# Moving the nine weight-load issues on GpSimd behind its two bias subtractions

## The diff under test

The loop that issues the weight loads on GpSimd moves from the start of the program to behind the two subtractions. The loads, their order among themselves, their semaphores and who waits for them stay the same.

```diff
     TE, VE, SE, SY, GP = nc.tensor, nc.vector, nc.scalar, nc.sync, nc.gpsimd
     pVQ = [pV, pO]
 
-    wmap = [(gatew_sb, gatew_d, "lg"), (left_sb, left_d, "lg"),
-            (wq_sb, wq_d, "qk"), (wk_sb, wk_d, "qk"), (wv_sb, wv_d, "v"),
-            (wg_sb, wg_d, "g"), (wlin_sb, wlin_d, "ow"), (wo_sb, wo_d, "ow")]
-    w_tot = {g: 0 for g in s_wg}
-    for dst, srcd, grp in wmap:
-        kk = srcd.shape[0]
-        GP.dma_start(dst[:, :].rearrange("p (k c) -> p k c", k=kk),
-                     srcd.rearrange("k p c -> p k c")).then_inc(s_wg[grp], 16)
-        w_tot[grp] += 16
-    GP.dma_start(right_sb[:, :], right_d[:, :]).then_inc(s_wg["ow"], 16)
-    w_tot["ow"] += 16
-
     def dma_xc(c):
...
     GP.tensor_tensor(blin_lo_t[:, :], crow_s[0:1, 0:D], blin_hl[0:1, :], ALU.subtract)
     g_bl = s_gp.inc(GP.tensor_tensor(wgb_lo_t[:, :], crow_s[0:1, D : D + FH], wgb_hl[0:1, :],
                                      ALU.subtract))
+    wmap = [(gatew_sb, gatew_d, "lg"), (left_sb, left_d, "lg"),
+            (wq_sb, wq_d, "qk"), (wk_sb, wk_d, "qk"), (wv_sb, wv_d, "v"),
+            (wg_sb, wg_d, "g"), (wlin_sb, wlin_d, "ow"), (wo_sb, wo_d, "ow")]
+    w_tot = {g: 0 for g in s_wg}
+    for dst, srcd, grp in wmap:
+        kk = srcd.shape[0]
+        GP.dma_start(dst[:, :].rearrange("p (k c) -> p k c", k=kk),
+                     srcd.rearrange("k p c -> p k c")).then_inc(s_wg[grp], 16)
+        w_tot[grp] += 16
+    GP.dma_start(right_sb[:, :], right_d[:, :]).then_inc(s_wg["ow"], 16)
+    w_tot["ow"] += 16
     SY.wait_ge(s_gp.h, g_bl)
```

## The program it belongs to

```python
# x: (8, 2048, 1024)
xn = layernorm(x)
# attention branch, 8 heads of 64, gamma = sigmoid(decay_log)
q = elu(xn @ W_Q.T) + 1;  k = elu(xn @ W_K.T) + 1;  v = xn @ W_V.T
S = gamma * S + k^T v;    z = gamma * z + k          # scan over t
y = (q S) / (q . z + 1e-6) * sigmoid(xn @ W_g_w.T + W_g_b)
attn = y @ W_O.T
# feed-forward branch: linear layer with top-2 of 8 experts of rank 4
w, idx = top_k(softmax(xn @ gate_w.T), 2)
ffn = xn @ W_lin.T + b_lin + sum_k w_k * (xn @ left[idx_k]) @ right[idx_k]
out = x + attn + ffn
```

## The kernel as it stood

| | us |
|---|---|
| time, median of 2 runs | 439.85 (438.83 to 440.86) |
| the profiled execution, its own time | 439.16 |
| its span, slowest core | 438.1 (all cores 434.3 to 438.1) |
| TensorE matmuls busy | 310.9 (71%) |
| VectorE busy | 205.9 (47%) |
| ScalarE busy | 131.0 (30%) |
| GpSimd busy | 24.8 (6%) |

### Profiler output for the unedited kernel

One profiled execution on the slowest core, in us unless ns is written; L12 is line 12 of the kernel. 1 busy time (PEld: TensorE's weight loads), 2 busy tenths in 40 slices (PEclk: granted clock), 3 DMA queues, 4 the chain that ended last, 5 costly groups with the idle time before them and its releaser, 6 DMA issues.

```text
span 438.1 us, 6492 instructions; the slowest of 8 cores (434.3 to 438.1 us)
## 1 busy us (share of the span) xinstructions
PE 310.9 (71%) x2066; PEld 142.0 (32%) x2066; DVE 205.9 (47%) x807; ACT 131.0 (30%) x281; POOL 24.8 (6%) x64
## 2 busy tenths in 40 slices
PE   0003975208889988377989893688999895689966
PEld 0002332103444433223444342334444443344421
DVE  5041454124564537454575264735564376464641
ACT  2745221655124233324421244230222231300000
POOL 8200001100000000210000000200000002000000
PEclk9999999558999999569999997569999996899977
DMA  7999994000320220000231100001001100010111
GB/s 168 150 270 197 168 161 76 1 0 1 97 74 24 98 96 1 0 1 36 61 98 50 48 1 1 2 0 48 21 31 49 48 2 1 0 50 1 48 49 49
DMA packets 12851, 24.96 MB, mean 57 GB/s; under 512 B 2929, under 2 KB 7153, under 8 KB 12818
## 3 DMA queue, kind: packets, MB, share of 16 engines
q0 software_dynamic: 7856, 7.49, 12.4%
q1 hardware_dynamic: 4962, 17.05, 11.6%
HBM read 23.63 MB, written 8.39 MB: 73 GB/s over the span
## 4 chain that ended last, share of the span: by engine, by line
PE 57%; ACT 14%; DVE 13%; issue 9%; POOL 3%; DMA 1%; DVEq 1%; ACTq 0%; SPq 0%; POOLq 0%
PE pQK L781 14%; PE pQK L793 7%; PE pG L577 7%; PE pA L396 5%; PE pQK L396 5%; PE pO L573 4%; PE pV L573 4%; ACT scr1b L285 3%; PE pQK L785 2%; DVE S_sb L711 2%; PE pT L339 2%; ACT gsig L585 2%; PE pQK L788 2%; DVE A_sb L622 1%; ACT scr1b L288 1%
## 5 line engine op out<-in xcount | busy, mean ns | idle before, releaser
L781 PE MATMUL pQK<-wlin_sb,xnfm 128*128 128x512 bf16 x256 | 65.0, 400 | 0.2
L802 DVE TENSOR_TENSOR out_sb<-pQK,x_sb 128x512 f32<-128x512 f32 x32 | 22.1, 691 | 76.0 <-PE pQK L793 76.0
L577 PE MATMUL pG<-wg_sb,xnfm 128*128 128x512 bf16 x128 | 53.6, 419 | 0.0
L573 PE MATMUL pO<-wv_sb,xnfm 128*128 128x512 bf16 x64 | 28.8, 449 | 20.1 <-DVE den_r L723 19.2
L585 ACT ACTIVATE gsig<-pG 128x512 bf16<-128x512 f32 x16 | 9.6, 597 | 108.3 <-PE pG L582 97.6
L793 PE MATMUL pQK<-wo_sb,ygfm 128*128 128x512 bf16 x128 | 34.0, 389 | 0.0
L781 PEld LDWEIGHTS pQK<-wlin_sb,xnfm 128*128 128x128 bf16 x256 | 24.6, 102 | 28.4 <-issue 6.2
L573 PE MATMUL pV<-wv_sb,xnfm 128*128 128x512 bf16 x64 | 25.2, 394 | 9.7 <-DVE den_r L723 6.7
L411 ACT ACTIVATE phir<-phiw 128x512 bf16<-128x512 f32 x32 | 19.8, 629 | 34.4 <-DVE phiw L405 34.3
L622 DVE TENSOR_TENSOR A_sb<-pA,masks 128x128 bf16<-128x128 f32 x64 | 18.1, 282 | 20.5 <-PE pG L609 20.5
L744 DVE SCALAR_TENSOR_TENSOR ygtm<-gsig,den_r,pA 128x64 bf16<-128x64 bf16 x128 | 25.9, 275 | 0.5
(11 more groups left out here) (137 smaller groups left out, 466.5 us busy)
## 6 DMA issues: line engine op xcount, KB each, us to landing
x_sb<-x SPq DMA_DIRECT2D x16, 512.0 KB, 7.9
out<-out_sb SPq DMA_DIRECT2D x16, 512.0 KB, 3.0
wlin_sb<-wlin POOLq DMA_DIRECT2D x1, 2048.0 KB, 60.4
wq_sb<-wq POOLq DMA_DIRECT2D x1, 1024.0 KB, 25.5
wk_sb<-wk POOLq DMA_DIRECT2D x1, 1024.0 KB, 37.3
wv_sb<-wv POOLq DMA_DIRECT2D x1, 1024.0 KB, 43.4
wg_sb<-wg POOLq DMA_DIRECT2D x1, 1024.0 KB, 49.9
wo_sb<-wo POOLq DMA_DIRECT2D x1, 1024.0 KB, 61.9
```

The lines of the kernel that those rows point to most:

```text
L573: ins = TE.matmul(pVb[:, :], xnfm[:, 1024 * k + cs * 128 : 1024 * k + cs * 128 + 128], wv_sb[:, FH * k : FH * k + FH], start=(k == 0), sto ...
L577: TE.matmul(pG[:, :], xnfm[:, 1024 * k + cs * 128 : 1024 * k + cs * 128 + 128], wg_sb[:, FH * k : FH * k + FH], start=(k == 0), stop=False)
L781: TE.matmul(pQK[bank][:, :], xnfm[:, 1024 * k + cs * 128 : 1024 * k + cs * 128 + 128], wlin_sb[:, D * k + 512 * n : D * k + 512 * n + 512] ...
L802: ins = VE.tensor_tensor(out_sb[:, cp * D + 512 * n : cp * D + 512 * n + 512], pQK[bank][:, :], x_sb[:, cx * D + 512 * n : cx * D + 512 * ...
```

## On the chip

Slower: a run takes 0.66% more time than it did.

| | before | after |
|---|---|---|
| time, median, us | 439.48 (14 runs) | 442.34 (15 runs) |
| profiled execution, its own time / its span, us | 439.16 / 438.1 | 443.14 / 442.0 |
| spans of the eight cores, us | 434.3 to 438.1 | 437.5 to 442.0 |
| TensorE matmuls busy, us | 310.9 | 311.0 |
| GpSimd busy, us | 24.8 | 24.7 |

The ratio is 1.0066, with a 95% interval of 1.0049 to 1.0082: 2.9 us slower (2.2 to 3.6). It is small, but clear of noise.

What follows compares the result with a forecast made beforehand. Two chains, x's arithmetic and the weight loads, were taken to race to the first projection matmul at 43.91 us; wk landing near 46 adds 2 us: 439.85 + 2 = 441.8 us, range 438.8 to 445.0.

Steps and rivals of the forecast that it cites:

- wk had only 2.2 us to spare: At the first projection matmul (43.91 us): wk, issued at 4.43, landed at 41.7, so little slack before a later issue costs.
- Early x tiles gain nothing, since tcol stands behind the issues on GpSimd: Start of the kernel: x0 to x3 can arrive earlier, but GpSimd reaches tcol at 19.4 us, against 19.45 before.
- 4 us of DMA time lost, so wk lands near 46 instead of 41.7: Up to about 14 us, DMA work falls from 11 to about 7 us, all lost before wk; projections start 2 us later.
- x4 to x9 finish before wk in either order: Loads at the start: the six later x tiles land before wk in both kernels, so all lost DMA time precedes wk.
- The later x tiles go out about 1 us sooner: Start of the kernel: the x tiles after the first four are issued about 1 us earlier than before.
- The way to over 2% slower, wk 10 us late: x4 to x9 crowd the first weights; wk lands at 52, projections start 8 us late, 448 to 450 us; chance 0.06.

## Afterwards

### Why the prediction was right, and how well its size is known

The direction and the mechanism were right, the size at most a little low: +2 us was predicted, +2.9 measured (2.2 to 3.6), and 442.34 us against a forecast of 441.8. Measured again on another chip, the change cost 0.55%, 2.4 us (1.3 to 3.6), which doesn't exclude 2.

**The main cause.** The late issue of the weights leaves the DMA engines partly idle, and wk, which the first projection needs and which is the only weight that anything waits for, lands at 46.6 us instead of 41.2 (means of the eight cores), while the transposed x is ready at 42.8. The first projection starts 3.2 us later, and the kernel is 2.9 us slower. In a second trace of the changed kernel wk landed at 45.2 and the projection started 1.8 us later. With all weights issued as late as in the changed kernel, but x4 to x9 held back until wk had landed (at 35.0), the kernel took 1.0009 times the time before (0.9992 to 1.0025). With wq and wk alone issued first again it took 1.0017 times that time. With wk given a wait of its own the mean core was back at 436.2 us (436.4 before), although the slowest core, at a lower clock, was not. With nothing changed in the kernel before but wk loaded behind wv, it was 5.1 us slower (4.2 on the mean core).

**"wk had only 2.2 us to spare": right, and it is the step that the direction hangs on.** A chain 10 us late at its head costs only what exceeds the slack at its end; here wk came 5.4 us later and 3.2 us of it reached TensorE (4.0 and 1.8 us in the second trace).

**"Early x tiles gain nothing, since tcol stands behind the issues on GpSimd": right.** The tcol operations, GpSimd's small part in the statistics of x, went from 19.45 to 18.70 us on the cores profiled (19.0 to 18.8 on the mean), and the transposed x was ready 0.4 us earlier on the mean. GpSimd reached them with at most 0.4 us of idle time on any core; on the four cores where it had any, ScalarE's last sum of x came 0.15 to 0.36 us after GpSimd's last issue, so there the two ended almost together.

**"4 us of DMA time lost, so wk lands near 46 instead of 41.7": right within what the traces can tell.** The forecast was +4.3 us for wk. Three traces have all these loads issued in the same order and at the same times: two of the changed kernel, and the one in which wk only has its own wait. Against the one trace of the kernel before, wk came 5.4, 4.0 and 3.4 us later, so the 5.4 of the first trace alone doesn't make the forecast too small. The stream of loads as a whole lost less: its last large load, wo, landed 3.2, 2.4 and 2.3 us later (73.5, 72.7 and 72.6 instead of 70.3 on the mean). The loss of busy DMA time itself was reckoned as 11 against 7 us up to 14 us; on the mean of the cores it was 11.5 against 9.5 (9.0 in the second trace), so 2 to 2.5 us and not 4. With x4 to x9 issued ahead of SyncE's wait for the subtractions, so that they filled the hole, wo landed at 69.4, and wk at 39.5. So the 4 us were somewhat high for the stream and about right for wk, which is partly luck: wk lost 1.1 to 2.2 us more than the stream in each of the three traces, and where these lie isn't settled. The weights and x4 to x9 mix otherwise than before, and no run kept the hole and their old mixing apart.

**"x4 to x9 finish before wk in either order": borne out.** The last of them landed between 38.7 and about 41.2 us in the kernel before and between about 36 and 39.3 in the changed one, on every core ahead of wk. Holding them back behind wk brought wk forward by 10.1 to 11.6 us, at least the 9.6 us that their 3.1 MB take at 326 GB/s, the rate at which they ran without rivals.

**"The later x tiles go out about 1 us sooner": low.** The first of x4 to x9 was issued at 13.0 us instead of 15.9 on the mean (14.6 to 18.1 before), 2.9 us sooner, but their issues then took SyncE 7 to 10.5 us instead of 3.5 to 4.5, and ended 2.2 us later than before. It belongs to the different mixing, and what it did to wk is not separated.

**The way to over 2% slower, wk 10 us late: it did not happen.** wk was issued 9.4 us later and landed 5.4 us later, since x0 to x3 had shared the engines with the weights before and were now in when the weights began. By that count a 10 us delay at the issue would come through in full only if nothing else had been moving in those 10 us; no run tried it.

**Not foreseen in size, and small:** the subtractions began at 7.75 us instead of 9.37, where about 8.3 was reckoned, since the two casts that they wait for ran faster without GpSimd's issues beside them.

### What to carry to other kernels

In a stretch where the DMA engines are full, ask of a load that is moved not how much later it is issued but how much DMA time stays empty, and how much slack the one load has that somebody waits for. Order the loads by who needs them first: six tiles read at 82 us had gone ahead of a weight needed at 43. But look at what else that user waits for: with wk in at 35.0 or 39.5 us instead of 41.2 no run was faster than the kernel before, since the transposed x is ready only at 42.8. One semaphore for two weights makes the first user wait for both; a wait of its own for the second can hide as much lateness as the first one's matmuls take, here up to 8.8 us (43.18 to 51.96), of which that run needed 1.4.

### What the runs showed of the hardware

The two VectorE casts of one row took 0.95 and 0.78 us beside GpSimd's weight issues and 0.62 and 0.40 us when GpSimd stood idle, in the changed kernel and in that with only wq and wk issued first. In the latter the two weights were already moving, so it is GpSimd's issuing and not the traffic of the loads that goes with the longer casts. The timeline of the kernel before, core 0:

```profile
6.65 0.95 DVE L180 CAST blin_hl<-crow_s 1x1024 bf16<-1x1024 f32 x1
7.03 1.06 POOL L158 DMA_DIRECT2D wlin_sb<-wlin  x1
7.53 0.78 DVE L181 CAST wgb_hl<-crow_s 1x512 bf16<-1x512 f32 x1
```

and of the kernel after, core 0:

```profile
6.65 0.62 DVE L168 CAST blin_hl<-crow_s 1x1024 bf16<-1x1024 f32 x1
7.20 0.40 DVE L169 CAST wgb_hl<-crow_s 1x512 bf16<-1x512 f32 x1
```

The Trainium skill, "SBUF — State Buffer", Who interferes with whom, says that VectorE's casts can contend with GpSimd, which writes the descriptors of its loads over a port pair that both share. The trace agrees in direction, by 0.33 and 0.38 us, but the casts were stretched, not held back until GpSimd was done: the first ended at 7.60, in the middle of an issue that ran from 7.03 to 8.09.

The time of the slowest core depends on one core's clock. With wk's wait split off, the mean of the core spans was 0.2 us under that of the kernel before, and its median time 1.8 us over it, since in six of the eight runs compared a single core was granted 0.888 or 0.889 of the clock and took 440.7 to 441.2 us. In the kernel before, cores at 0.907 took 435.7 us on the mean and cores at 0.896 438.5. What makes one core fall lower isn't shown; where differences are a few microseconds, the mean of the cores tells more than the slowest.
